# A token-conditioning residual kernel in fp32: another order of the work in the first two batches, with small operations moved between engines

## The edit

The statistics of batch 0 are done by VectorE in one go ahead of the second weight sum, and TensorE spreads mean and deviation one part earlier (`mean_first` ahead of part 1, `dev_first` ahead of part 2, `first_fill(0)` inside part 2); VectorE, ScalarE and TensorE are reordered to match. The first warming has 24 matmuls for 18, the second 7 for 8. The four net matmuls of the first layer all have full depth (the rest of the buffer is cleared to zero) and go to four column groups; the turn of their rows becomes a matmul with `join`, which adds the two groups of the first net. `batch_sum` uses four column groups, one for each feature tile, with the three nets accumulated in each. The packing of batch 1's statistics goes from VectorE to GpSimd, `nets_weigh` and `add_b1` from VectorE to ScalarE. For batches 1 and 2 the store of the statistics is issued ahead of the reads of h. In chunk 1 `scaled_next` and `x_low` move, and in the prologue `nets_stats` and the `y_mul` of batch 1.

```diff
-WARM = (18, 8)
+WARM = (24, 7)
...
     class_cols = scratch("class_cols", [P, MODS, P], f32r)
-    net_h = scratch("net_h", [NR, D])
+    net_h = scratch("net_h", [P, D])
+    join = scratch("join", [P, NR])
     stage_more = scratch("stage_more", [P, 2, D])
...
-    def spread_stats(b):
+    def stats_write(b):
         sp.wait_ge(pack_turned, b)
...
+    def spread_stats(b):
         sp.wait_ge(stats_out, 16 * b)
...
     for n in NET:
+        if tiles[n][1] < P:
+            sp.wait_ge(stage_cleared, 1)
         stage_load(n)
...
             load_xT(b + 1)
+        if isinstance(b, int) and b < 2:
+            stats_write(b + 1)
         if not first:
...
             h_read(b, 1)
+        if not (isinstance(b, int) and b < 2 or last):
+            stats_write(b + 1)
         if not last:
...
         rstd(xaggr, TT * (b + 1), xve, xve_done, xrs, xrs_done, xmv, slice(0, TT), b + 1)
-        if isinstance(b, int) and b < 2:
+        if isinstance(b, int) and b == 0:
...
     pool.memset(class_cols[:, :, :].bitcast(f32), 0.0).then_inc(cols_cleared, 1)
+    pool.memset(stage_more[:, :, :], 0.0).then_inc(stage_cleared, 1)
     pool.memset(minus_half[:, :], -0.5).then_inc(half_ready, 1)
...
     def first_chunk():
         path_ids(1)
-        for t in range(TT):
+        for t in range(TT - 1):
             gather(1, t)
+        x_rstd(1)
+        gather(1, TT - 1)
         class_ids(1)
-        x_rstd(1)
         net_rstd()
...
     def nets_rows():
         act.wait_ge(pe_used, count(PE_TILES, NET[-1]))
-        act.activation(net_h[:, :], o_ps[0:NR, 0, :], ACT.Copy).then_inc(net_hid_rows, 1)
+        act.activation(net_h[:, :], o_ps[:, 0, :], ACT.Copy).then_inc(net_hid_rows, 1)
+    def nets_join():
+        act.activation(join[0:NR, :], ident[0:NR, 0:NR], ACT.Copy).then_inc(joined, 1)
+        act.activation(join[NR:P, 0:32], ident[NR:P, NR:P], ACT.Copy).then_inc(joined, 1)
+        act.activation(join[NR:P, 32:NR], ident[NR:P, 0:NR - 32], ACT.Copy).then_inc(joined, 1)
...
+    def nets_weigh():
+        act.wait_ge(net_turned, 1)
+        act.wait_ge(cols_cleared, 3)
+        turned = o_ps[:, 0, 0:FT * NR].rearrange("p (k q) -> p k q", q=NR)
+        for n in range(NETS):
+            cols = slice(32 * n, 32 * n + BATCHES)
+            act.activation(mT[:, :, cols], turned[:, :, cols], ACT.Copy, scale=w_mix[:, 2 + n:3 + n]).then_inc(mT_ready, 1)
+    def add_b1():
+        act.wait_ge(batch_turned, 1)
+        for h in range(FT):
+            act.activation(batch_bias[:, h, :], o_ps[:, 0, h * BATCHES:(h + 1) * BATCHES], ACT.Identity,
+                           bias=ib1_cols[:, h:h + 1]).then_inc(batch_bias_ready, 1)
     def batch_copy():
-        act.wait_ge(batch_summed, 1)
-        act.activation(net_h[:, :], o_ps[0:NR, 1, :], ACT.Copy).then_inc(batch_rows, 1)
+        act.wait_ge(batch_summed, NETS * FT)
+        act.activation(net_h[:, :], o_ps[:, 1, :], ACT.Copy).then_inc(batch_rows, 1)
...
     sum_first(1)
+    x_high(0, 1)
+    mean_diagonal()
     sum_high(1)
-    x_high(0, 1)
+    sum_first(2)
+    dev_diagonal()
     act.wait_ge(table_in, 16)
...
     act.activation(class_tab[:, :], class_tab[:, :].bitcast(f32), ACT.Copy, scale=tab_sign).then_inc(tab_hi_done, 1)
-    sum_first(2)
-    mean_diagonal()
     sum_high(2)
+    nets_join()
     sum_first(3)
-    dev_diagonal()
     sum_high(3)
...
         x_high(1, 1)
+        nets_weigh()
         batch_copy()
-        for k in range(FT):
-            w2_high(k)
+        w2_high(0)
+        w2_high(1)
+        add_b1()
+        w2_high(2)
+        w2_high(3)
         act.wait_ge(batch_bias_ready, FT)
...
             ts_high(b, 3)
+        if first:
+            x_high(b + 1, 0)
         h_high(b, 0)
...
         if not last:
-            x_high(b + 1, 0)
+            if not first:
+                x_high(b + 1, 0)
             x_high(b + 1, 1)
...
-            def pack_first():
...
         sum_low(0)
-        x_stats(0, 0)
-        x_stats(0, 1)
+        for t in range(TT):
+            x_stats(0, t)
         sum_blocks(1)
-        x_stats(0, 2)
-        x_stats(0, 3)
+        x_low(0, 1)
+        high_diagonal()
         sum_low(1)
-        x_low(0, 1)
         sum_blocks(2)
-        high_diagonal()
+        tab_low()
         sum_low(2)
+        scaled_first()
+        centre_tile(0)
         sum_blocks(3)
-        tab_low()
-        scaled_first()
+        ts_mult(0, 0)
         sum_low(3)
-        centre_tile(0)
-        ts_mult(0, 0)
         w_low(4)
...
             x_stats(1, t)
+        w_low(13)
+        h_low(0, 0)
         nets_stats()
-        h_low(0, 0)
-        w_low(13)
         w_low(14)
         w_low(15)
-        pack_first()
         turn_stats(1)
...
         x_low(1, 1)
-        nets_weigh()
-        y_mul(1, 0)
-        y_mul(1, 1)
+        for t in range(TT):
+            y_mul(1, t)
         onehot_next(1)
...
         scaled_next(1)
-        y_mul(1, 2)
-        y_mul(1, 3)
         y_add(1, 0)
-        add_b1()
         y_add(1, 1)
...
             y_mul(b + 1, 3)
+        if first:
+            x_low(b + 1, 0)
+            out_stats(b - 1, 2)
         h_low(b, 0)
         h_low(b, 1)
+        if not (first or last):
+            x_low(b + 1, 0)
+        if not first:
+            out_stats(b - 1, 2)
         if not last:
-            x_low(b + 1, 0)
-        out_stats(b - 1, 2)
-        if not last:
-            onehots(b + 1)
+            onehot_next(b + 1)
+        if not (first or last):
+            scaled_next(b + 1)
         out_sum(b - 1, 2)
...
         out_stats(b - 1, 3)
+        if first:
+            scaled_next(b + 1)
         if not last:
...
     def nets_hidden():
         for c in range(NETS + 1):
-            n, depth = max(c - 1, 0), tiles[NET[c]][1]
+            at = 32 * (0, NETS, 1, 2)[c]
             stage_wait(pe, NET[c])
-            pe.matmul(o_ps[32 * n:32 * n + 32, 0, :], sT[0:depth, c, :], stage[NET[c] % STAGE][0:depth, :],
-                      start=(c != 1), stop=(c != 0)).then_inc(pe_used, 1)
+            pe.matmul(o_ps[at:at + 32, 0, :], sT[:, c, :], stage[NET[c] % STAGE], start=True, stop=True).then_inc(pe_used, 1)
     def nets_hidden_turn():
         pe.wait_ge(net_hid_rows, 1)
+        pe.wait_ge(joined, 3)
         for k in range(FT):
-            ins = pe.transpose(o_ps[:, 0, k * NR:(k + 1) * NR], net_h[:, k * P:(k + 1) * P], ident[0:NR, 0:NR])
+            ins = pe.matmul(o_ps[:, 0, k * NR:(k + 1) * NR], net_h[:, k * P:(k + 1) * P], join[:, :], start=True, stop=True)
         ins.then_inc(net_hid_turned, 1)
...
     def nets_turn():
...
         for k in range(FT):
-            ins = pe.transpose(o_ps[:, 0, k * NR:(k + 1) * NR], net_h[:, k * P:(k + 1) * P], ident[0:NR, 0:NR])
+            ins = pe.transpose(o_ps[:, 0, k * NR:(k + 1) * NR], net_h[0:NR, k * P:(k + 1) * P], ident[0:NR, 0:NR])
         ins.then_inc(net_turned, 1)
...
             pe.wait_ge(class_bias_ready, 1)
-        k, j = i // NETS, i % NETS
-        ins = pe.matmul(o_ps[32 * j:32 * j + 32, 1, :], mT[:, k, 32 * j:32 * j + 32], keep[:, i, :],
-                        start=(k == 0), stop=(k == FT - 1))
-        if i == NETS * FT - 1:
-            ins.then_inc(batch_summed, 1)
+        j, k = i // FT, i % FT
+        ins = pe.matmul(o_ps[32 * k:32 * k + 32, 1, :], mT[:, k, 32 * j:32 * j + 32], keep[:, NETS * k + j, :],
+                        start=(j == 0), stop=(j == NETS - 1))
+        ins.then_inc(batch_summed, 1)
     def batch_turn():
...
         for k in range(FT):
-            ins = pe.matmul(o_ps[:, 0, k * BATCHES:(k + 1) * BATCHES], net_h[:, k * P:(k + 1) * P], fold[0:NR, :],
+            ins = pe.matmul(o_ps[:, 0, k * BATCHES:(k + 1) * BATCHES], net_h[:, k * P:(k + 1) * P], fold[:, :],
                             start=True, stop=True)
...
         warm(WARM[1])
+        mean_first()
         x_high_part(1)
         x_low_part(1)
-        mean_first()
+        dev_first()
         x_high_part(2)
+        first_fill(0)
         x_low_part(2)
-        dev_first()
         x_high_part(3)
-        first_fill(0)
         x_low_part(3)
...
-    fold = np.zeros((P, BATCHES), np.float32)
+    fold = np.tile(np.eye(32, BATCHES, dtype=np.float32), (P // 32, 1))
     net_vecs = np.zeros((NETS, 32, 3, D), np.float32)
     for n, name in enumerate(_NETS):
-        fold[32 * n:32 * n + BATCHES] = np.eye(BATCHES)
         net_vecs[n, 0:BATCHES] = np.stack([cond(name + v) for v in ("_b2", "_g", "_be")])
...
```

More of the change, by code:

```diff
@@ L205, in build @@
         class_bias_ready = sem("class_bias_ready")
+        stage_cleared = sem("stage_cleared")
+        joined = sem("joined")
         net_hid_rows = sem("net_hid_rows")
@@ L941, in scaled_first @@
                                          ALU.is_equal, ALU.mult).then_inc(scaled_ready, 1)
-            def onehots(b):
-                onehot_next(b)
-                scaled_next(b)
             def onehot_next(b):
@@ L1171, in nets_stats @@
                 dve.wait_ge(net_rows_in, 16 * 3)
```

(8 more changed lines are left out.)

## What the kernel has to compute

```python
def _mlp_ln(s, W1, b1, W2, b2, g, b):
    h = jax.nn.silu(s @ W1 + b1) @ W2 + b2
    return _ln(h, g, b)
h = _ln(x, pw_g[pathway_ids], pw_b[pathway_ids])
h = _ln(h, cp_g[compartment_ids], cp_b[compartment_ids])
t = _ln(x, tm_g[time_steps], tm_b[time_steps])
m = x + _mlp_ln(memory_state, ...)[:, None, :]
n = x + _mlp_ln(noise_state, ...)[:, None, :]
r = x + _mlp_ln(resource_state, ...)[:, None, :]
s = _ln(x, ms_g[scale_type], ms_b[scale_type])
w = jax.nn.softmax(aw)
cat = jnp.concatenate([w[0] * h, w[1] * t, w[2] * m, w[3] * n, w[4] * r, w[5] * s], axis=-1)
x = x + _mlp_ln(cat, int_W1, int_b1, int_W2, int_b2, int_g, int_be)
```

## Baseline

| | before |
| --- | --- |
| device time, median of 3 | 945.82 us (945.70 to 946.86) |
| the profiled execution | 946.53 us, span 944.8 us |
| TensorE (PE) busy | 932.2 us, 99% |
| VectorE (DVE) busy | 805.3 us, 85% |
| ScalarE (ACT) busy | 274.4 us, 29% |
| GpSimd (POOL) busy | 440.5 us, 47% |

### Its profile

One profiled execution on the slowest core, in us unless ns is written; L12 is line 12 of the kernel. 1 busy time (PEld: TensorE's weight loads), 2 busy tenths in 40 slices (PEclk: granted clock), 3 DMA queues, 4 the chain that ended last, 5 costly groups with the idle time before them and its releaser, 6 DMA issues.

```text
span 944.8 us, 13584 instructions
## 1 busy us (share of the span) xinstructions
PE 932.2 (99%) x4205; PEld 747.2 (79%) x4205; DVE 805.3 (85%) x1184; ACT 274.4 (29%) x343; POOL 440.5 (47%) x613
## 2 busy tenths in 40 slices
PE   8999999999999999999999999999999999999997
PEld 7577887878888787887878888787888878788785
DVE  7899979898888888887988888888888988888655
ACT  5534133132322413222241422313232231323211
POOL 3354444644445463454555346355444536446022
PEclk9999999999999999999999999999999999999999
DMA  9974567658565674856758475764847566475331
GB/s 324 338 284 156 187 171 227 189 136 241 155 219 138 204 207 117 237 140 217 178 161 233 118 236 139 236 168 137 242 144 224 138 217 190 121 233 146 94 85 64
DMA packets 98994, 174.56 MB, mean 185 GB/s; under 512 B 11552, under 2 KB 50464, under 8 KB 95008
## 3 DMA queue, kind: packets, MB, share of 16 engines
q0 software_dynamic: 22976, 66.07, 29.1%
q1 hardware_dynamic: 44032, 91.87, 28.0%
q10 hardware_dynamic: 31968, 16.39, 5.9%
HBM read 141.54 MB, written 32.75 MB: 184 GB/s over the span
## 4 chain that ended last, share of the span: by engine, by line
PE 86%; DVE 7%; DMA 3%; issue 1%; ACT 1%; SPq 1%; ACTq 0%; DVEq 0%; POOL 0%; POOLq 0%
PE hid_ps L1502 22%; PE hid_ps L1503 21%; PE hid_ps L1504 21%; PE o_ps L1603 3%; PE o_ps L1601 3%; PE made_ps L1603 3%; PE made_ps L1601 3%; PE made_ps L1602 3%; PE o_ps L1602 3%; PE made_ps L1454 1%; DMA h_turned<-y_sb 1%; DMA keep<-int_W 1%; DVE v_ring L984 1%; DVE yst L1014 1%; DVE y_sb L1011 1%
## 5 line engine op out<-in xcount | busy, mean ns | idle before, releaser
L1502 PE MATMUL hid_ps<-cat_hi,w_hi 128*128 128x512 f32 x1008 | 396.6, 393 | 1.1 <-DVE cat_lo L989 1.1
L1503 PE MATMUL hid_ps<-cat_lo,w_hi 128*128 128x512 f32 x1008 | 392.7, 390 | 0.0
L1504 PE MATMUL hid_ps<-cat_hi,w_lo 128*128 128x512 f32 x1008 | 392.3, 389 | 0.0
L1502 PEld LDWEIGHTS hid_ps<-cat_hi,w_hi 128*128 128x128 f32 x1008 | 189.1, 188 | 50.9 <-issue 11.1
L1504 PEld LDWEIGHTS hid_ps<-cat_hi,w_lo 128*128 128x128 f32 x1008 | 189.2, 188 | 40.1
L1503 PEld LDWEIGHTS hid_ps<-cat_lo,w_hi 128*128 128x128 f32 x1008 | 189.2, 188 | 38.2
L553 POOL DMA_INDIRECT pw_rows<-pw,path_now x64 | 89.3, 1396 | 114.2 <-DVE y_sb L1030 98.4
L560 POOL DMA_INDIRECT pw_rows<-cp,class_now x64 | 87.7, 1371 | 41.8 <-DVE y_sb L1005 24.8
L740 ACT ACTIVATE cat_hi<-v_ring 128x1024 fp32r<-128x1024 f32 x64 | 66.7, 1060 | 134.2 <-issue 83.2
L574 POOL DMA_DIRECT2D r_sb<-x x60 | 56.9, 949 | 98.8 <-DVE r_sb L1093 92.7
L766 ACT ACTIVATE z_sb<-hid_ps,batch_bias 128x512 f32<-128x512 f32 x64 | 43.9, 689 | 169.8 <-PE hid_ps L1504 168.2
(11 more groups left out here) (179 smaller groups left out, 1366.8 us busy)
## 6 DMA issues: line engine op xcount, KB each, us to landing
x_sb<-xp SPq DMA_DIRECT2D x16, 1024.0 KB, 5.1
out<-r_sb SPq DMA_DIRECT2D x63, 256.0 KB, 2.0
xc<-xT SPq DMA_DIRECT2D x15, 1024.0 KB, 8.6
h_turned<-y_sb ACTq DMA_DIRECT2D x60, 256.0 KB
r_sb<-x POOLq DMA_DIRECT2D x60, 256.0 KB, 4.3
v_ring<-h_turned SPq DMA_DIRECT2D x60, 256.0 KB, 2.8
stats_bc<-token_stats SPq DMA_DIRECT2D x120, 64.0 KB
ids_sb<-ids SPq DMA_DIRECT2D x16, 256.0 KB, 5.2
```

Source lines behind the costliest of these rows:

```text
L1502: pe.matmul(acc, w1_hi[:, k, cols], hi, start=start, stop=False)
L1503: pe.matmul(acc, w1_hi[:, k, cols], lo, start=False, stop=False)
L1504: return pe.matmul(acc, w1_lo[:, k, cols], hi, start=False, stop=stop)
```

## On the chip

New time over old: 0.9979, so close to no change.

| | before | after |
| --- | --- | --- |
| device time, median | 946.62 us (945.70 to 948.61, 22 runs) | 944.54 us (943.69 to 945.38, 22 runs) |
| ratio | | 0.9979, 95% interval 0.9973 to 0.9984 |
| the profiled execution | 946.53 us, span 944.8 us | 943.69 us, span 942.0 us |
| TensorE busy | 932.2 us | 930.0 us |
| VectorE busy | 805.3 us | 803.6 us |

The change is worth 2.1 us in the medians, half of what was forecast; 941.8 us was forecast with 944.2 as the upper end, counted from a median of 945.82 us of three runs, which over 22 runs is 946.62. The profiled execution of after is its fastest of 22: it shows 2.8 us, and the runs of after spread over 1.7 us, which the experiments bear on.

The account below looks back on a forecast made before the run. TensorE was taken to bound the kernel, its matmuls back to back past 20 us. Terms: -2.9 - 0.9 + 0.4 - 1.0 - 0.3 + 0.3 = -4.4 us, to 941.4, stated as 941.8 for possible new waits; range 940.4 to 944.2.

Parts of the forecast that it names:

- The four net matmuls, 2.9 us less: First-layer net matmuls on TensorE: at full depth in four column groups, two waves of 0.9 us replace 3.8 us.
- That the loads had only one to two microseconds of slack: VectorE and the loads trail TensorE this closely up to 100 us; new waits may return, so 941.8 us, not 941.4.
- The batch sum, 0.9 us less: Batch sum on TensorE: goes from eight waves to six, 0.9 us less.
- The turn of the net rows, 0.4 us more: Turn of the net rows on TensorE: now a real matmul, it doubles its pieces, an estimated 0.4 us more.
- The wait of batch 2, 1.0 us: First scaled pair of batch 2: 1.1 us wait from VectorE's late statistics; their sooner write was counted as 1.0 us gained.
- The wait ahead of the turn of the net vectors, 0.3 us less: TensorE's 0.5 us gap before that turn shrinks by 0.3 us, as VectorE loses small operations.
- The head, 0.3 us lost: First parts: longer warming can lift clock 0.64 to 1.0, but load and four statistics hold the next sum; 0.3 us lost.

## Looking back

### Why the forecast was wrong in its largest term

The forecast was 941.8 us, 4 us less than before; the measured gain is 2.1 us (ratio 0.9979, interval 0.9973 to 0.9984), and the time of 944.54 us lies above the range. The direction was right, and so were the parts of the sum on the batch sum and the head. The largest term failed, a small one failed too, and one was too low.

**Main cause.** The largest part of what the change gains comes from the earlier store of batch 2's statistics together with the new orders of ScalarE and VectorE in chunk 1 (the two were not tried apart). That part alone, on the kernel before, took 945.30 us, ratio 0.9981 (0.9972 to 0.9990), and with that part alone undone the changed kernel took 948.06 us, ratio 1.0002 (0.9990 to 1.0014). The rest is the shorter batch sum (0.9 us) and an earlier second fill of h (0.3 us). What the forecast counted as the largest gain, the four net matmuls side by side, is given back as a wait for a load. With the net matmuls undone the kernel took 944.19 us against 944.54; with the net matmuls left side by side and three loads of 192 KB moved behind the tiles that come next, it took 941.99 us (ratio 0.9948, 0.9935 to 0.9962).

In the median, the first 59 us gained nothing. In the changed kernel and in four kernels that differ from it only in its loads or its net matmuls, the device time is 884.6 us more than the start of the first fill of h in the profiled execution. By that, an estimate, the fill starts at 59.9 us in a median run of the changed kernel (944.54 - 884.6), where the profiled execution of before has it at 59.67. All of the gain lies behind the fill.

Point by point:

- **The four net matmuls, 2.9 us less: the step that failed.** The forecast took their shortening straight to the end. The length was right: 1.0 us (28.08 to 29.07) for 3.8, since four column groups of full depth run abreast. But six output matmuls behind them need weight tiles, and the loads of four of these are issued only when the first four matmuls have freed the buffers, at 29 to 33 us, behind a backlog. The last of the buffers came free 2.8 us sooner than before, and yet the last tile's load was issued at 32.69 us for 32.19. It lands at 45.2 us. TensorE comes to the six at 44.8 us in before and 42.6 in after, and to the last of them 1.3 us later: at 46.1 in before, where it does not wait, and at 43.9 in after, ahead of the landing. Most of the 1.7 us lost at the six (3.6 us for 1.85) is the tile's own delay, by an estimate: with the net matmuls in three groups and the load issued at the same time the tile landed at 43.8 us, where TensorE would have found it. The saving also moved the class gathers of the other queue from about 40.4 to 37.7 us; that they delay the tile is likely, and was not tried alone. TensorE's lead over the kernel before fell from 2.2 to 0.5 us in the profiled execution, the fastest of 22; that it falls further in the others is inferred from their spread (943.69 to 945.38 us, against 944.13 to 944.45 with three groups) and from an execution of the kernel with the later load of x, in which the fill of h starts 0.7 us later and the time is 944.43 us for 943.69. The run with the net vectors behind those tiles lands it at 41.7 us, and the lead stays: its 941.99 us is 2.2 us below the 944.19 of the kernel with three groups, which is 2.8 less the 0.5 of the longer turn, and the fills of h are as far apart (57.35 and 59.55 us). That pair differs in two edits, so this last number is inferred; three groups with the vectors moved was not run.
- **That the loads had only one to two microseconds of slack** was in the forecast, as a reason for 0.4 us. It should have been a term: the issue of the last tile (32.19 us) and the arrival of TensorE (46.1 us) were to be read in the trace before. Its landing was not, but two loads of 256 KB issued 11 to 13 us ahead of it show 17.5 and 17.8 us from issue to landing, and the load of x, issued 10 us behind it, 5.7 us.
- **The batch sum, 0.9 us less: right.** 2.78 us for 3.63.
- **The turn of the net rows, 0.4 us more: near enough.** It takes 0.96 us for 0.42 to the next matmul, 0.5 us more.
- **The wait of batch 2, 1.0 us: right in mechanism, low in size.** The profiled execution of before loses 1.1 us there. The run of this part alone gains 1.8 us in the medians, so most executions of the kernel before seem to lose more. The savings ahead of it needed it too: this wait ends with a round trip through DRAM, whose result VectorE took up at 130.78 us in before and at 131.16 with this part of the changed kernel undone. So with the part undone, all that TensorE had won by then was lost, and more: in the longest of its runs, the profiled one, it idled 3.2 us, and the granted clock over the next 5 us was 0.66, which cost another 1.6 us (eight matmuls in 3.5 us for 1.9).
- **The wait ahead of the turn of the net vectors, 0.3 us less: wrong.** It is 0.52 us in both. The chain that ends it (class sum on TensorE, copies on ScalarE, VectorE's rows) starts on TensorE and moves with it. In its place the second fill of h came 0.3 us sooner behind the first (3.7 us for 4.0): VectorE now does the low part of h ahead of the net statistics, and the wait of 0.2 us on it is gone.
- **The head, 0.3 us lost: near enough, by two larger numbers that cancel.** The longer warming gave a granted clock of 1.00 for 0.64 and 1.4 us, and the wait for the mean's diagonal behind the four statistics took the 1.4 us back; the net matmuls start at 28.08 us for 28.09.

The Trainium skill, "DMA: Bandwidth & Descriptors", section "Queues, rings and completion order", says that each DMA engine takes up the descriptors of one ring in order and goes round between the rings of different queues at each packet. The runs agree with the order in one queue: issuing the load of x, on the same queue, behind two later tiles made the tile ahead of it no earlier (944.33 us), and taking 576 KB out from ahead of it did (landing at 41.7 for 45.2 us). The turns between queues fit what is left: in the kernel with the later load of x, GpSimd's queue moved 0.83 MB between 41 and 44 us, with the three groups 0.39 MB, and the tile landed at 45.9 and at 43.8 us.

### What to carry to other kernels

When work is taken off the bounding engine, list for the next tens of microseconds each operand that comes by DMA, and set its landing (issue plus time to landing) against the engine's new arrival; a load that is just in time before is a wait after. The landing can move too, when the saving also brings other transfers forward (here the tile landed at 45.2 us for 43.8). Look at which loads stand ahead of it in the queue though they are needed much later, and put them behind. A wait that ends with a DRAM round trip, which does not start sooner with the saving, has to be taken away together with the work ahead of it, or the gain of that work is lost. And where an edit changes the spread of the times (1.7 us here, 0.2 us with the vectors moved), look for a load that the engine waits for.

### What the runs showed of the hardware

- Net matmuls of 128, 64 and 32 rows into column groups did not run side by side, even those in different groups (eight pieces in 3.8 us, 0.47 us each); at full depth in four groups the eight pieces took 1.0 us. Whether it is the unequal depth that keeps them apart was not tried by itself.
- A backlog delays the issue as well as the transfer. SyncE's issues of the three 192 KB loads took 1.4, 1.8 and 2.7 us each in after, and 0.5 to 0.9 us with these loads behind the tiles; the first issue after a pause took 0.33 to 0.35 us. With these 576 KB more ahead of it, the issue of one 256 KB load ended up 2.3 us later, and its landing took 1.2 us longer on top, where the bytes alone make an estimated 1.5 us at the 393 GB/s of 32 to 36 us. The rest of the 3.5 us is open.
- A load issued at the same time (32.7 to 32.8 us) landed at 43.8 and 44.0 us in two kernels and at 45.2 and 45.9 us in two others, in which the gathers of the other queue were issued 2.7 us sooner.
- In the five microseconds in which TensorE idled 3.2 us the granted clock stayed at 1.00; over the next five it was 0.66 on average, that is partly at the lower of its two levels. After the 1.1 us of idle time in before it stayed at 1.00.
